# Two graph layers on one core: the row of s spread by TensorE, casts moved to ScalarE, the edges reordered

**Profiler page.** The page is one execution under the profiler, slowest core; times in us unless marked ns, Lnnn a source line. Parts: engine busy times, 40 slices in busy tenths (PEclk is TensorE's granted clock), DMA queues, the critical chain, the costliest instruction groups (busy, mean ns, idle before and its releaser), DMA issues. The chain is left out here.

```text
span 1371.7 us, 42719 instructions
## 1 busy us (share of the span) xinstructions
PE 1227.7 (90%) x16661; PEld 1196.5 (87%) x16661; DVE 1141.9 (83%) x2405; ACT 862.3 (63%) x1540; POOL 206.6 (15%) x237
## 2 busy tenths in 40 slices
PE   0787887899889988988899888999999999999997
PEld 0776777788888888988898888999999999999997
DVE  6788888999999999999999668788888877677764
ACT  5522222535353545454454788999999999989891
POOL 3102220122022102211220403111111110000000
PEclk9989999999999999999999999999999999999999
DMA  9899999999999999999997011111111110000000
GB/s 315 324 409 390 420 417 414 357 392 393 377 405 393 381 380 400 404 383 380 400 403 288 24 38 66 40 39 39 39 39 39 39 40 17 17 17 17 9 2 10
DMA packets 81287, 306.99 MB, mean 224 GB/s; under 512 B 31728, under 2 KB 43568, under 8 KB 48432
## 3 DMA queue, kind: packets, MB, share of 16 engines
q1 hardware_dynamic: 53584, 287.73, 53.5%
q10 hardware_dynamic: 27616, 18.05, 4.6%
HBM read 290.64 MB, written 15.11 MB: 223 GB/s over the span
## 5 line engine op out<-in xcount | busy, mean ns | idle before, releaser
L388 PE MATMUL psum<-gparts,arena 128*128 128x195 bf16 x6784 | 588.7, 249 | 13.1 <-DVE arena L372 10.7
L388 PEld LDWEIGHTS psum<-gparts,arena 128*128 128x128 fp8e4 x6784 | 586.0, 98 | 15.3 <-issue 13.9
L337 ACT ACTIVATE arena<-arena,d_col 128x512 int8<-128x512 f32 x848 | 524.5, 710 | 44.0 <-DVE arena L369 42.8
L696 PE MATMUL psum<-arena 128*128 128x192 bf16 x4096 | 383.3, 255 | 14.1 <-DVE arena L485 11.5
L696 PEld LDWEIGHTS psum<-arena 128*128 128x128 fp8e4 x4096 | 356.6, 102 | 20.4 <-issue 17.2
L472 DVE TENSOR_SCALAR arena<-arena 128x2048 fp8e4<-128x2048 int32 x246 | 303.3, 1259 | 32.8 <-DMA arena<-adj 30.6
L838 ACT ACTIVATE arena<-psum 128x512 uint16<-128x512 f32 x128 | 75.5, 591 | 299.3 <-PE psum L679 298.1
L679 PEld LDWEIGHTS psum<-pack,arena 128*128 128x128 fp8e4 x4096 | 115.0, 95 | 118.8 <-issue 118.4
L679 PE MATMUL psum<-pack,arena 128*128 128x16 bf16 x4096 | 121.4, 169 | 102.2 <-DVE arena L472 88.9
L345 DVE TENSOR_SCALAR arena<-words 128x512 uint16<-128x512 uint16 (+1 forms) x424 | 102.2, 314 | 86.9 <-PE psum L388 82.6
L369 DVE TENSOR_TENSOR arena<-arena 128x2048 uint16<-128x2048 uint16 x106 | 131.1, 1237 | 31.2 <-ACT arena L337 26.9
(11 more groups left out here) (110 smaller groups left out, 694.1 us busy)
## 6 DMA issues: line engine op xcount, KB each, us to landing
arena<-adj SPq DMA_DIRECT2D x256, 1024.0 KB, 8.1
partial_sums<-gparts ACTq DMA_DIRECT2D x44, 195.0 KB, 7.0
arena<-partial_sums SPq DMA_DIRECT2D x11, 780.0 KB, 4.3
arena<-s_row SPq DMA_DIRECT2D x16, 256.0 KB, 3.4
pair_s<-s_row ACTq DMA_DIRECT2D x11, 256.0 KB, 8.6
arena<-x ACTq DMA_DIRECT2D x16, 128.0 KB, 6.6
x_rows<-arena ACTq DMA_DIRECT2D x16, 128.0 KB, 6.5
wh_rows<-arena ACTq DMA_DIRECT2D x16, 128.0 KB, 15.8
```

What stands on the lines that cost most here:

```text
L337: last = nc.scalar.activation(sign[:, h % 2, k, :], s_rows[:, par, :], ACT.Sign, bias=d_col[:, t:t + 1])
L388: last = nc.tensor.matmul(psum[:, 4 * par + b, g * 3 * DE:(g + 1) * 3 * DE], m[:, slot, (h % 2) * HC + k, b * P:(b + 1) * P].bitcast(FP8), ...
L696: last = nc.tensor.matmul(psum[:, bank, 0:3 * D], m8[:, t, :], h_parts[:, tt, :, :].rearrange("p c d -> p (c d)"), start=False, stop=(tt = ...
```

**Timings so far.**

| what | value |
| --- | --- |
| time, median of 3 runs (lowest to highest) | 1371.7 us (1370.14 to 1371.95) |
| profiled execution: its own time, its span | 1373.57 us, 1371.7 us |
| busy in the span: PE, DVE, ACT, POOL | 1227.7, 1141.9, 862.3, 206.6 us |
| DMA rate, 50 us windows | 306 to 418 GB/s up to 750 us, at most 71 later |
| TensorE's last unbroken stretch | 846.10 to 1362.33 us |
| last output written | 1371.7 us |

**Task.**

```python
# layer 0
h = relu(layernorm(x))
x = x + (adj == 1) @ h + h
# layer 1
h = relu(layernorm(x))
wh = h @ weight_w
s, d = wh @ weight_a[:64, 0], wh @ weight_a[64:, 0]
e = leaky_relu(s[:, None] + d[None, :], 0.01)
attention = softmax(where(adj > 0, e, -1e9), axis=1)
x = x + attention @ wh + bias
```

**Patch.**

- Each turn's row of s is spread over the partitions by four matmuls into PSUM bank 7 (a column of s broadcast as the weight, the identity as the moving operand), instead of a 256 KB broadcast load from DRAM. ScalarE copies the four columns first. The projection moves to bank 6.
- `build`: GpSimd keeps one product over both halves, two subtractions and the sum; ScalarE does the four casts. The last two superblocks use the old form (`build_alone`).
- The weighted rows are stored with their column of ones, so as contiguous rows of 260 values.
- At the hand-over: the last pair's blocks, the first spread and the first split of the second stage move into the last turn, and the steps after it are reordered on three engines.
- The last 16 tiles of the last superblock are multiplied block by block; each block is copied, finished and stored by itself.

```diff
-        pair_s = sb("pair_s", [P, 2, 2 * P], F32)
+        pair_cols = sb("pair_cols", [P, SUP], F32)
+        pair_s = psum[:, 7, 0:SUPW].rearrange("p (n i) -> p n i", n=2)
...
+                def spread_s(sup):
+
+                    pe.wait_ge(cols_taken, sup + 1)
+                    pe.wait_ge(pair_signs, done(sup * 2))
+                    for b in range(SUP):
+                        last = nc.tensor.matmul(psum[:, 7, b * P:(b + 1) * P],
+                                                pair_cols[:, b:b + 1].broadcast_to([P, P]), ident[:, :],
+                                                start=True, stop=True)
+                    last.then_inc(s_spread, 1)
...
-                def load_pair_s(sup):
-
-                    act.wait_ge(s_stored, sup * 16 + 32)
-                    act.wait_ge(pair_signs, done(sup * 2))
-                    act.dma_start(pair_s[:, :, :].rearrange("p n i -> p (n i)"), s_sups[sup].broadcast_to([P, SUPW])
-                                  ).then_inc(pair_s_in, 16)
+                def take_cols(sup):
+
+                    act.wait_ge(wh_copied, done(sup + 1))
+                    if not fresh(sup):
+                        act.wait_ge(s_spread, sup)
+                    nc.scalar.activation(pair_cols[:, :], s_col[:, bass.ds(sup * SUP, SUP)], ACT.Copy
+                                         ).then_inc(cols_taken, 1)
...
+                def cast_high(sup):
+                    wait_apart(act, scaled, sup + 1)
+                    nc.scalar.activation(parts_of(sup)[:, 0, :, 0, :], g_full[:, 0], ACT.Copy)
+                    nc.scalar.activation(parts_of(sup)[:, 1, :, 0, :], g_full[:, 1], ACT.Copy).then_inc(high_ready, 1)
+
+                def cast_mid(sup):
+                    wait_apart(act, high_taken, sup + 1)
+                    nc.scalar.activation(parts_of(sup)[:, 0, :, 1, :], g_full[:, 0], ACT.Copy)
+                    nc.scalar.activation(parts_of(sup)[:, 1, :, 1, :], g_full[:, 1], ACT.Copy).then_inc(mid_ready, 1)
...
-                    act.dma_start(wh_sups[sup], wh[:, :, 0:D]).then_inc(wh_stored, 16)
+                    act.dma_start(wh_sups[sup], wh).then_inc(wh_stored, 16)
...
                 def build(sup):
 
+                    gp = parts_of(sup)
+                    pool.wait_ge(exp_ready, done(sup + 1))
+                    nc.gpsimd.tensor_tensor(
+                        g_full[:, :], wh.unsqueeze(1).broadcast_to([P, 2, SUP, DE]),
+                        exps.unsqueeze(3).broadcast_to([P, 2, SUP, DE]), ALU.mult).then_inc(scaled, 1)
+                    nc.gpsimd.tensor_tensor(wh_sum, wh_sum, wh[:, :, 0:D], ALU.add)
+                    wait_apart(pool, scaled, sup + 1)
+                    wait_apart(pool, high_ready, sup + 1)
+                    nc.gpsimd.tensor_tensor(g_full[:, :], g_full[:, :], gp[:, :, :, 0, :], ALU.subtract
+                                            ).then_inc(high_taken, 1)
+                    wait_apart(pool, high_taken, sup + 1)
+                    wait_apart(pool, mid_ready, sup + 1)
+                    nc.gpsimd.tensor_tensor(gp[:, :, :, 2, :], g_full[:, :], gp[:, :, :, 1, :], ALU.subtract
+                                            ).then_inc(g_built, 1)
+
+                def build_alone(sup):
...
@@ VectorE, in the last turn and after it
+                        if last_turn(turn) and r == 7:
+                            edges_of(dve, 0, 0, 1, 1)
+                            split(dve, 0, 0, 2, 1)
...
@@ TensorE, in a turn and after the last
+                            if last_turn(turn) and r == 7:
+                                for half in range(2):
+                                    multiply_block(pair, 1, 1, half)
...
+                        if pair is not None and r == 5 and not last_turn(turn):
+                            spread_s(pair + 1)
...
@@ ScalarE, in a turn and after the last
-                        elif r == 6:
+                        elif r == 6 and not last_turn(turn):
                             take_exps(sup)
-                        elif r == 7:
+                        elif r == 7 and not last_turn(turn):
+                            cast_high(sup)
+                        pair_steps(turn, pair, r)
+                        if r == 7 and not last_turn(turn):
                             copy_s(sup)
-                        pair_steps(turn, pair, r)
+                            cast_mid(sup)
...
                 store_x1(NS - 1)
-                signs(act, 0, 0, 3, 1)
                 root(NS - 1)
+                copy_s(NS - 2)
                 signs(act, 0, 0, 4, 1)
+                take_exps(NS - 2)
                 copy_turned(NS - 1)
-                signs(act, 0, 0, 5, 1)
+                for h in range(5, 7):
+                    signs(act, 0, 0, h, 1)
                 take_exps(NS - 1)
+                signs(act, 0, 0, 7, 1)
                 copy_s(NS - 1)
-                for h in range(6, NH):
-                    signs(act, 0, 0, h, 1)
...
@@ TensorE, end of the second stage
+        def multiply_last(pe):
+
+            s, par, h = NS - 1, 1, NH - 2
+            v, slot = order(s, par, h // 2, 0)
+            wait_apart(pe, masks_ready, done(v * 2 + 2))
+            for b in range(SUP):
+                for k in range(CT):
...
+                last.then_inc(block_done, 1)
...
@@ VectorE, end of the second stage
-                    finish(NS - 1, 1, 0)
+                    for b in range(SUP):
+                        finish(NS - 1, 1, 0, b, 1)
```

More of the change, by code:

```diff
@@ L103, in gnn_two_layers @@
         x1_dram = nc.dram_tensor("x1_rows", [NS, P, SUP * D], F32, kind="Internal").ap()
-        wh_dram = nc.dram_tensor("wh_rows", [NS, P, SUP * D], F32, kind="Internal").ap()
+        wh_dram = nc.dram_tensor("wh_rows", [NS, P, SUP * DE], F32, kind="Internal").ap()
         partial_dram = nc.dram_tensor("partial_sums", [NE, P, SUP * 2 * 3 * DE], F32, kind="Internal").ap()
@@ L200, in link, with parts_of @@
                 self.wait(self.eng, self.sem, self.n)
+        def parts_of(sup):
+            return gparts[:, bass.ds(sup * SUP, SUP), :, :, :].rearrange("p t g c d -> p g t c d")
         def inverse_root(link, inv, var, t, share=1.0):
@@ L297, in gnn_two_layers @@
         signs_ready, low_ready, masks_ready = sem("signs_ready"), sem("low_ready"), sem("masks_ready")
+        block_done = sem("block_done")
         chunk_done, first_copied, sums_ready = sem("chunk_done"), sem("first_copied"), sem("sums_ready")
@@ L306, in gnn_two_layers @@
         gen_in, factors_in, factors_ready = sem("gen_in"), sem("factors_in"), sem("factors_ready")
-        pair_s_in, pair_signs, pair_edges_ready, pair_low_ready, pair_masks = (
-            sem("pair_s_in"), sem("pair_signs"), sem("pair_edges"), sem("pair_low"), sem("pair_masks"))
+        cols_taken, s_spread, pair_signs, pair_edges_ready, pair_low_ready, pair_masks = (
+            sem("cols_taken"), sem("s_spread"), sem("pair_signs"), sem("pair_edges"), sem("pair_low"),
+            sem("pair_masks"))
         pair_done, pair_copied = sem("pair_done"), sem("pair_copied")
         pair_stored = [sem("pair_stored0"), sem("pair_stored1")]
+        scaled, high_ready, high_taken, mid_ready = (
+            sem("scaled"), sem("high_ready"), sem("high_taken"), sem("mid_ready"))
         partial_chain, partial_ready = sem("partial_chain"), sem("partial_ready")
@@ L394, in multiply1 @@
                 last.then_inc(chunk_done, 1)
+        def multiply_last(pe):
[4 more added lines that the diff above has]
+                for k in range(CT):
+                    tt = (NCH - 1) * CT + k
+                    for g, m in ((0, edges), (1, low)):
+                        last = nc.tensor.matmul(
+                            psum[:, 4 * par + b, g * 3 * DE:(g + 1) * 3 * DE],
+                            m[:, slot, k, b * P:(b + 1) * P].bitcast(FP8),
+                            gparts[:, tt, g, :, :].rearrange("p c d -> p (c d)"),
+                            start=False, stop=(tt == T - 1), skip_group_check=True)
+                last.then_inc(block_done, 1)
         with nc.Block() as block:
@@ L546, in take_wh @@
                     dve.wait_ge(wh_stored, sup * 16 + 16)
-                    got = psum[:, 7, 0:SUP * (D + 2)].rearrange("p (k n) -> p k n", k=SUP)
+                    got = psum[:, 6, 0:SUP * (D + 2)].rearrange("p (k n) -> p k n", k=SUP)
                     nc.vector.tensor_copy(wh[:, :, 0:D], got[:, :, 0:D])
@@ L635, in _ @@
                 add_x(NS - 1)
-                edges_of(dve, 0, 0, 1, 1)
-                split(dve, 0, 0, 2, 1)
                 centre(NS - 1)
@@ L642, in _ @@
                 split(dve, 0, 0, 4, 1)
+                split(dve, 0, 0, 5, 1)
                 take_wh(NS - 1)
@@ L647, in _ @@
                 dve.sem_inc(d_abs_ready, 1)
-                split(dve, 0, 0, 5, 1)
                 edges_of(dve, 0, 0, 3, 1)
                 split(dve, 0, 0, 6, 1)
+                split(dve, 0, 0, 7, 1)
```

(125 more changed lines are left out.)

**Estimate beforehand.** The end was taken as the adj stream's end, where VectorE is nearly always busy, plus TensorE's idle time around the hand-over, plus the tail. Savings of 5 + 4 + 3 = 12 us gave 1359.5 us, range 1350 to 1368.

**Outcome.** Run time went down by 1.1%.

The changed kernel takes 1354.64 us (median of 4 runs, 1352.90 to 1361.36) where the kernel before takes 1370.92 us: a ratio of 0.9888, 95% interval 0.9861 to 0.9916, so 16.3 us less. A second set beside the experiments gave 1355.79 against 1372.95 us, 0.9870 (0.9848 to 0.9892).

A forecast was written before the change was run, and what follows sets the result against it.

The forecast's parts named there:

- the stream: While adj streams in, until about 760 us: moving casts off GpSimd frees VectorE time, 5 us over 15 turns.
- the hand-over: TensorE's idle time between the stages, 13 us: reordered edges, ready before the last turn ends, take back about 4 us.
- the tail: Last matmul to last write, 9.3 us: with one block left when TensorE ends, 3 us saved.
- the one on the transfers: In the stream: dropping the broadcast of s and 512 small packets helps the adj wait by at most 1 us a turn.
- The bound of 1 us a turn: In the stream: VectorE's wait for adj, the most that dropping the transfers could help; not in the sum.
- The casts: Four 621 ns instructions a turn leave GpSimd; 2.5 us less there frees about 0.7 us of VectorE, half counted: 5 us.
- The halving: In the stream: only half of VectorE's freed 0.7 us a turn counted, since adj is then waited for sooner.
- The way to a slower kernel: ScalarE waits in order for GpSimd twice a turn; 1 us a turn costs 15 us, about 1375 us; slower: chance 0.07.
- TensorE's four extra matmuls a turn: In each turn of the stream: about 0.27 us each, on an engine the turn does not wait for.

**Why the prediction was right, and which of its terms were off.**

- **The time and the direction were right.** 1359.5 us with a range of 1350 to 1368 was forecast, 1354.6 and 1355.8 us were measured, 16.3 and 17.2 us less than the kernel before. The sum of 12 us (5 for the stream, 4 for the hand-over, 3 for the tail) was 4 to 5 us short: the stream gained more than was counted, the tail less.
- **The main cause: while adj streams in, two burdens went that together set the length of a turn: part of GpSimd's work, mostly its casts, which slowed VectorE, and the 256 KB broadcast of s, which delayed adj.** VectorE's last unpack of adj starts at 738.7 and 740.8 us in two profiles of the changed kernel, 751.1 us before; with the old order of the hand-over put back, which leaves the stream as changed, it starts at 742.1 us. So 9 to 12.4 us came from the stream. With GpSimd's old form, casts included, put back the kernel took 1364.03 us, 8.2 us more than the changed kernel beside it (1355.79 us); with the row of s alone loaded from DRAM again it took 1364.07 us. Against the kernel before, measured beside each, these are ratios of 0.9940 and 0.9954, where the changed kernel has 0.9870 and 0.9888: by these the row alone costs 9 to 11.5 us.
- **The two work on different sides of VectorE.** With the casts back VectorE was busy for 682.7 us of the stream in place of 674.3, and waited for adj as little as in the changed kernel (23.6 and 24.2 us). With the row loaded and the weighted rows stored as before it was busy for 673.8 us but waited for adj for 30.5 us. The stream is as long as VectorE's work plus what it waits, and either burden alone holds about half of the stream's gain back (last unpack at 746.0 us with the casts back, 746.9 with the row alone). The two are not independent: SyncE waited for a clamp on VectorE to free the buffer before 241 of the 256 loads of adj, in the kernel before and in the changed one. And they overlap: beside the old transfers GpSimd's old form makes the stream 2.5 us longer (749.5 to 752.0 us), without them 5.2 us (741.7 to 746.9), in one profile of each. That goes with the single steps back (8.2 us for the casts, 7.9 for the transfers, 4.7 for the hand-over) adding up to more than the 17.2 us that the whole change gained beside them.
- **The step that failed is the one on the transfers.** It said that their going (the row's 256 KB a turn, the short packets of the weighted rows) helps by at most the 1 us a turn that VectorE waited for adj, and put nothing into the sum. Measured, the two together are worth 7.9 us, and it is the row's: with the weighted rows alone in short packets again the kernel took 1351.64 us, no longer than the changed kernel. The bound of 1 us a turn was about right for the eleven turns that load the row; that much should have entered. The size fits the bytes: 11 loads of 256 KB are 2.9 MB, 7.4 us at the 391 GB/s of the kernel before between 300 and 720 us. The streams agree: their length times their rate is 288.6 to 288.8 MB in the kernels that load the row and 285.4 to 286.1 MB in those that don't, all at 383 to 387 GB/s with the DMA engines busy for 98 or 99% of the time. That it is the bytes, and not another property of that load, was not tried with a smaller row.
- **The casts were somewhat under-sized.** 5 us were counted: 2.5 us less GpSimd time were to free 0.7 us of VectorE a turn, half of that counted, over 15 turns. The ratio that it names, 2.76 to 1.70 us for eight spreads beside GpSimd and without it, gives 0.95 us by itself, and the new form runs in 14 turns: half of that is 6.7 us. Undone, with the rest of GpSimd's old form, it cost 8.2 us, 3.9 to 7.3 of them at the last unpack. The halving reckoned that adj would be waited for sooner; with the row's transfer gone as well, that wait fell instead, from 30.6 to some 24 us over the stream. And the gain came later than counted: by 300 us both kernels had done 92 clamps, and there VectorE waited for adj (21.2 us before, 20.3 after).
- **The hand-over was nearly right in size, for another reason.** 4 us were expected from edges that are ready sooner; with the old order put back alone the kernel took 1360.52 us, 4.7 us more than the changed kernel beside it. What sets the start of the second block of code (the second stage after its first steps) is ScalarE: the block begins 4.1 us after ScalarE's last sign with either order, and the new order spares ScalarE two activation table loads of 1.28 us and 3.4 us of waiting for the turned s.
- **The tail was over-sized.** 3 us were counted, since one block of four would be left when TensorE ends. The profiles show 1.6 us from TensorE's last matmul to the end (9.4 to 7.8); no kernel undid this part. The chain of waits shows why: TensorE gives a block every 2.77 us, but VectorE's finish of one block takes 3.15 us (it begins at 1335.82 and again at 1338.97 us), so it falls behind from the first block on and begins the fourth at 1345.27 us, 1.5 us after the last matmul. Steps on a quarter of the data take 0.22 to 0.24 us where they took 0.42 to 0.44.
- **The way to a slower kernel did not happen.** The prediction's strongest rival was that ScalarE, waiting for GpSimd twice a turn, would be late. From 300 to 720 us it is GpSimd that waits for ScalarE's casts, 14.6 and 28.5 us, and no wait of ScalarE for GpSimd is listed; the changed kernel's waits, beginning with engine, line and tile:

```profile
POOL gparts L1085 <- ACT gparts L926: 28.5, 9, 3.2
...
POOL g_full L1081 <- ACT gparts L921: 14.6, 9, 2.1
```

- TensorE's four extra matmuls a turn were priced about rightly (0.27 us each forecast, 288 ns measured) and cost nothing that the profile shows: its wait for the clamps fell in the same stretch from 31.1 to 26.0 us.

**What to carry to other kernels.**

Where one engine and the transfers are both nearly full in a stage, count what the change takes off each, instead of choosing the one that "bounds" it: VectorE's work fell by 6 to 9 us and its wait for adj by 6 to 7 us, and putting back either GpSimd's casts or the row's load lost about half of the gain or more. In a stage that is full of transfers, price a broadcast load over the partitions by the bytes that land and not by its source, as far as these runs show it: the 2 KB row landed as 256 KB a turn, and its eleven loads cost 8 to 11.5 us; TensorE spread the row at no cost that the profile shows. Before finishing a result in pieces, compare the time of one piece with the rate at which pieces come: at 3.15 us against 2.77 us the profile shows half of the expected gain.

**What the runs showed of the hardware that was not expected.**

GpSimd can more than double the time of the 2-byte VectorE instructions that it meets. VectorE's timeline before, of eight spreads of the pairs' edges beside GpSimd (it ran from 707 to 716 us) and the next eight without it:

```profile
714.09 2.59 DVE L345 TENSOR_SCALAR pair_edges<-words 128x256 uint16<-128x256 uint16 x8
737.95 1.17 DVE L345 TENSOR_SCALAR pair_edges<-words 128x256 uint16<-128x256 uint16 x8
```

In the kernel after the collision is smaller and falls on two groups of unpacks a turn; one of them, and one clear of GpSimd:

```profile
705.10 1.83 DVE L509 TENSOR_SCALAR arena<-arena 128x512 uint16<-128x512 uint16 x4
...
712.20 0.89 DVE L509 TENSOR_SCALAR arena<-arena 128x512 uint16<-128x512 uint16 x4
```

The Trainium skill, page "SBUF — State Buffer", section "Who interferes with whom", says that VectorE shares one of its two pairs of ports with GpSimd, and that where a VectorE instruction is in a mode that uses both pairs, whichever of the two engines issues first keeps the shared pair for its whole instruction and blocks the other. The trace agrees: the spreads took 2.59 us against 1.17 us, and the group of unpacks that began at 705.10 us ended 0.74 us after GpSimd's instruction beside it (704.87 to 706.19 us), not far from the 0.89 us that it takes alone. It works both ways: with the row's load and the short packets back GpSimd's last subtraction fell beside other VectorE instructions and took 3.13 us on average, against 1.48 us in the changed kernel (300 to 720 us).

Short packets cost no time here: the store of the weighted rows landed after 15.7 us with 256-byte packets and 9.4 us with 1040-byte ones, in a stage full of transfers, and the kernel's time did not rise (1351.64 us, ratio 0.9863, where the changed kernel has 0.9870 and 0.9888).
